# Mixture-of-experts stages: hidden rows computed as features x tokens, the first matrix streamed per tile

## The edit

The first matrix becomes the stationary operand, in six blocks of 128 features by two chunks of 96 or 97 rows, and the transposed tokens are streamed through it. The hidden rows come out as features x tokens, which is what the second matrix takes as its stationary operand; the stage `hT`, with its six transposes and two copies, goes away. The buffer for all first matrices is replaced by three slots, and SyncE loads the first matrix of each tile's expert ahead of the tile's rows. The second matrices stay resident. The banks of each stage are now double.

```diff
-        W1 = sb("w1_sb", [97, C, E0, FF])
+        W1S = sb("w1_slots", [97, W_SLOTS, C, FF])
...
-        ORDER_M = [("hT", 2), ("xT", 0), ("h", 1), ("y", 2)]
+        ORDER_M = [("xT", 0), ("h", 1), ("y", 2)]
...
-            sp.wait_ge(xg_written, 16 * TILES * (TOP0, TOP0 + TOP1)[layer])
-            for stage, i, r in m_steps(sp, layer, [("load", 0), ("store", 3)]):
+            E, tiles, t0 = LAYER[layer]
+            w1 = (w1_0, w1_1)[layer]
+            sp.wait_ge(r_done, layer + 1)
+            for stage, i, r in m_steps(sp, layer, [("weights", 0), ("load", 0), ("store", 3)]):
                 rows = bass.ds((i * UNROLL + r) * P, P)
-                if stage == "load":
+                if stage == "weights":
+
+                    e = sp.value_load(EID[0:1, bass.ds(i * UNROLL + r, 1)], min_val=0, max_val=E - 1)
+                    wait(sp, m_h_done, m_tiles(layer, i, r, 1 - W_SLOTS))
+                    slot = W1S[:, r % W_SLOTS]
+                    sp.dma_start(slot[0:96], w1[0:96, :, bass.ds(e, 1), :].rearrange("p c a f -> p c (a f)"))\
+                        .then_inc(w1_loaded[r % W_SLOTS], 16)
+                    sp.dma_start(slot[96:97, 1], w1[96:97, 1, bass.ds(e, 1), :].rearrange("p a f -> p (a f)"))\
+                        .then_inc(w1_loaded[r % W_SLOTS], 16)
+                elif stage == "load":
+                    if isinstance(i, int) and r == 0:
+                        sp.wait_ge(xg_written, 16 * TILES * (TOP0, TOP0 + TOP1)[layer])
                     wait(sp, m_xT_done, m_tiles(layer, i, r, -2))
                     sp.dma_start(XG_IN[r % 3], xg_dram[rows]).then_inc(xg_loaded[r % 3], 16)
...
                 elif stage == "h":
-                    e = expert(i, r)
+
+                    pe.wait_ge(w1_loaded[r % W_SLOTS], m_slot_loads(layer, i, r, W_SLOTS) * 32)
                     pe.wait_ge(m_xT_ready, this)
-                    wait(pe, m_act_ready, before)
-                    for b in range(2):
+                    wait(pe, m_act_ready, last_but_one)
+                    for k in range(FFK):
                         for c in range(C):
-                            mm = pe.matmul(PS[:, 2 + b, 0:HALF], XGT[k2][0:KC[c], c],
-                                           W1[0:KC[c], c, bass.ds(e, 1), b * HALF:(b + 1) * HALF]
-                                           .rearrange("p a f -> p (a f)"), start=c == 0, stop=c == C - 1)
+                            mm = pe.matmul(PS[:, 2 + 2 * k2 + k // 3, k % 3 * P:(k % 3 + 1) * P],
+                                           W1S[0:KC[c], r % W_SLOTS, c, k * P:(k + 1) * P], XGT[k2][0:KC[c], c],
+                                           start=c == 0, stop=c == C - 1)
                     mm.then_inc(m_h_done, 1)
-                elif stage == "hT":
-                    pe.wait_ge(m_act_ready, this)
-                    wait(pe, m_hT_ready_a, before)
-                    wait(pe, m_hT_ready_v, before)
-                    for k in range(FFK):
-                        mm = pe.transpose(PS[:, 4 + k // 3, (k % 3) * P:(k % 3 + 1) * P],
-                                          HID[k2][:, k * P:(k + 1) * P], ident)
-                    mm.then_inc(m_hT_done, 1)
...
                 elif stage == "h":
                     act.wait_ge(m_h_done, this)
-                    wait(act, m_hT_done, last_but_one)
-                    act.activation(HID[k2].rearrange("p (b f) -> p b f", b=2), PS[:, 2:4, 0:HALF], func)\
-                        .then_inc(m_act_ready, 1)
...
+                    act.activation(HIDT[k2].rearrange("p (b k) t -> p b (k t)", b=2),
+                                   PS[:, 2 + 2 * k2:4 + 2 * k2, 0:HALF], func).then_inc(m_act_ready, 1)
```

More of the change, by code:

```diff
@@ L53 @@
 ZERO_PARTS = 4
+W_SLOTS = 3
 EPS_LN = 1e-5
@@ L243, in build @@
         shared = area(FK * (3 * P + D))
-        HID = [shared[:, i * FF:(i + 1) * FF] for i in range(2)]
-        HIDT = [shared[:, (2 + i) * FF:(3 + i) * FF].rearrange("p (k t) -> p k t", k=FFK) for i in range(2)]
+        HIDT = [shared[:, i * FF:(i + 1) * FF].rearrange("p (k t) -> p k t", k=FFK) for i in range(2)]
         YG = [area(D) for _ in range(2)]
@@ L315, in zero_rows @@
                          ZERO[:, :].unsqueeze(1).broadcast_to([P, tiles, D])).then_inc(xg_zeroed, 16)
[L317 to L321, removed]
         def a_sync(sp):
@@ L346, in a_sync @@
                         e = u // 2 - 1
-                        load_expert(sp, e, w1_0, w2_0, loaded["experts0"])
+                        sp.dma_start(W2[:, e], w2_0[:, e]).then_inc(loaded["experts0"], 16)
         def a_tensor(pe):
@@ L764, in build @@
         xg_loaded = [sem(f"xg_loaded{i}") for i in range(3)]
+        w1_loaded = [sem(f"w1_loaded{i}") for i in range(W_SLOTS)]
         yg_stored = [sem(f"yg_stored{i}") for i in range(2)]
-        (m_xT_done, m_xT_ready, m_h_done, m_act_ready, m_hT_done, m_hT_ready_a, m_hT_ready_v, m_y_done,
-         m_y_ready) = sems("m_", "xT_done xT_ready h_done act_ready hT_done hT_ready_a hT_ready_v y_done y_ready")
-        ORDER_M = [("hT", 2), ("xT", 0), ("h", 1), ("y", 2)]
+        (m_xT_done, m_xT_ready, m_h_done, m_act_ready, m_y_done, m_y_ready) = sems(
+            "m_", "xT_done xT_ready h_done act_ready y_done y_ready")
+        ORDER_M = [("xT", 0), ("h", 1), ("y", 2)]
         LAYER = ((E0, NT0, 0), (E1, NT1, NT0))
@@ L796, in m_sync @@
         def m_sync(sp, layer):
-            _, tiles, t0 = LAYER[layer]
-            sp.wait_ge(xg_written, 16 * TILES * (TOP0, TOP0 + TOP1)[layer])
-            for stage, i, r in m_steps(sp, layer, [("load", 0), ("store", 3)]):
+            E, tiles, t0 = LAYER[layer]
+            w1 = (w1_0, w1_1)[layer]
+            sp.wait_ge(r_done, layer + 1)
+            for stage, i, r in m_steps(sp, layer, [("weights", 0), ("load", 0), ("store", 3)]):
                 rows = bass.ds((i * UNROLL + r) * P, P)
-                if stage == "load":
+                if stage == "weights":
[9 more added lines that the diff above has]
+                        sp.wait_ge(xg_written, 16 * TILES * (TOP0, TOP0 + TOP1)[layer])
                     wait(sp, m_xT_done, m_tiles(layer, i, r, -2))
@@ L809, in m_tensor @@
             E = LAYER[layer][0]
-            def expert(i, r):
-                return pe.value_load(EID[0:1, bass.ds(i * UNROLL + r, 1)], min_val=0, max_val=E - 1)
             pe.wait_ge(r_done, layer + 1)
             for stage, i, r in m_steps(pe, layer, ORDER_M):
-                before, this, k2 = m_tiles(layer, i, r), m_tiles(layer, i, r, 1), r % 2
+                before, this, last_but_one = (m_tiles(layer, i, r, n) for n in (0, 1, -1))
+                k2 = r % 2
                 if stage == "xT":
@@ L818, in m_tensor @@
                     pe.wait_ge(xg_loaded[r % 3], m_slot_loads(layer, i, r, 3) * 16)
-                    wait(pe, m_xT_ready, before)
+                    wait(pe, m_xT_ready, last_but_one)
                     for c in range(C):
-                        mm = pe.transpose(PS[0:96, 0, c * P:(c + 1) * P], XG_IN[r % 3][:, 96 * c:96 * c + 96], ident)
+                        mm = pe.transpose(PS[0:96, k2, c * P:(c + 1) * P], XG_IN[r % 3][:, 96 * c:96 * c + 96], ident)
                     mm.then_inc(m_xT_done, 1)
@@ L832, in m_tensor @@
                     mm.then_inc(m_h_done, 1)
-                elif stage == "hT":
+                elif stage == "y":
+                    e = pe.value_load(EID[0:1, bass.ds(i * UNROLL + r, 1)], min_val=0, max_val=E - 1)
                     pe.wait_ge(m_act_ready, this)
-                    wait(pe, m_hT_ready_a, before)
-                    wait(pe, m_hT_ready_v, before)
+                    wait(pe, m_y_ready, last_but_one)
                     for k in range(FFK):
-                        mm = pe.transpose(PS[:, 4 + k // 3, (k % 3) * P:(k % 3 + 1) * P],
-                                          HID[k2][:, k * P:(k + 1) * P], ident)
-                    mm.then_inc(m_hT_done, 1)
[L841 to L845, removed]
-                    for k in range(FFK):
-                        mm = pe.matmul(PS[:, 6, 0:D], HIDT[k2][:, k],
+                        mm = pe.matmul(PS[:, 6 + k2, 0:D], HIDT[k2][:, k],
@@ L858, in m_scalar @@
                     wait(act, m_h_done, last_but_one)
-                    act.activation(XGT[k2][0:96], PS[0:96, 0, 0:C * P].rearrange("p (c t) -> p c t", c=C),
+                    act.activation(XGT[k2][0:96], PS[0:96, k2, 0:C * P].rearrange("p (c t) -> p c t", c=C),
                                    ACT.Copy).then_inc(m_xT_ready, 1)
@@ L862, in m_scalar @@
                     act.wait_ge(m_h_done, this)
-                    wait(act, m_hT_done, last_but_one)
-                    act.activation(HID[k2].rearrange("p (b f) -> p b f", b=2), PS[:, 2:4, 0:HALF], func)\
-                        .then_inc(m_act_ready, 1)
-                elif stage == "hT":
-                    act.wait_ge(m_hT_done, this)
                     wait(act, m_y_done, last_but_one)
```

(20 more changed lines are left out.)

## The computation

```python
# layer 0: D = 192, F = 768, E = 8; xt is tokens x D
h = jax.nn.gelu(jnp.einsum('td,edf->etf', xt, W1) + b1[:, None, :], approximate=False)
y = jnp.einsum('etf,efd->etd', h, W2) + b2[:, None, :]
out = jnp.take_along_axis(y, routes[None, :, None], axis=0)[0] * prob_max[:, None]
# layer 1: E = 4, top 2
h = jax.nn.relu(jnp.einsum('btd,edf->ebtf', x, W1) + b1[:, None, None, :])
y = jnp.einsum('ebtf,efd->ebtd', h, W2) + b2[:, None, None, :]
ff = jnp.einsum('ebtd,bte->btd', y, combine)
```

## The kernel as it stood

| what | value |
|---|---|
| time, median of 3 runs | 1134.13 us (1131.5 to 1134.34) |
| the profiled execution: time, span | 1135.57 us, 1133.8 us |
| TensorE busy (PE), weight loads (PEld) | 858.1 us (76%), 683.6 us (60%) |
| VectorE, ScalarE, GpSimd busy | 483.5, 298.0, 343.8 us |
| first matrix, L829 | 174.8 us busy in 480 matmul records |
| second matrix, L847 | 127.0 us busy in 720 matmul records |
| transposes of the hidden rows, L838 | 50.6 us busy in 360 records |
| input transposes, L821 | 24.4 us busy in 120 records |
| DMA traffic | 58.29 MB, mean 51 GB/s |

### Profiler output for the unedited kernel

The page is one execution under the profiler, slowest core; times in us unless marked ns, Lnnn a source line. Parts: engine busy times, 40 slices in busy tenths (PEclk is TensorE's granted clock), DMA queues, the critical chain, the costliest instruction groups (busy, mean ns, idle before and its releaser), DMA issues.

```text
span 1133.8 us, 17717 instructions
## 1 busy us (share of the span) xinstructions
PE 858.1 (76%) x5418; PEld 683.6 (60%) x5419; DVE 483.5 (43%) x1489; ACT 298.0 (26%) x653; POOL 343.8 (30%) x520
## 2 busy tenths in 40 slices
PE   5887885079999598986998998896204999999600
PEld 4666663047788377764686777776202887788500
DVE  3664664201111479874566556664400111111155
ACT  1222221023232145442333333331000323232100
POOL 0443342500000444421445445442275000000174
PEclk9998997569999669886657668855555999999955
DMA  7436700111110423100000000000021111111033
GB/s 235 147 105 182 230 21 9 49 29 38 41 35 28 140 68 99 53 2 1 1 1 1 1 1 1 1 1 1 10 74 43 36 36 38 38 35 35 30 84 77
DMA packets 42594, 58.29 MB, mean 51 GB/s; under 512 B 5406, under 2 KB 34318, under 8 KB 42396
## 3 DMA queue, kind: packets, MB, share of 16 engines
q1 hardware_dynamic: 35196, 44.68, 13.4%
q0 software_dynamic: 4800, 9.59, 2.8%
q10 hardware_dynamic: 2528, 3.12, 1.0%
HBM read 36.07 MB, written 18.19 MB: 48 GB/s over the span
## 4 chain that ended last, share of the span: by engine, by line
PE 65%; DVE 11%; POOL 10%; issue 7%; ACT 3%; DMA 2%; ACTq 2%; SPq 0%; POOLq 0%; DVEq 0%
PE banks L829 15%; PE banks L847 10%; POOL tokens_by_expert L756 4%; PE banks L1378 4%; PE banks L838 4%; PE banks L357 3%; POOL scratch L1922 3%; PE banks L1462 3%; PE banks L368 3%; PE banks L1003 2%; PE banks L1405 2%; ACTq L498 2%; PE banks L1407 2%; PE banks L1488 2%; PE banks L1449 1%
## 5 line engine op out<-in xcount | busy, mean ns | idle before, releaser
L829 PE MATMUL banks<-w_sb,scratch 96*128 x480 | 174.8, 508 | 0.7 <-ACT scratch L859 0.4
L887 DVE TENSOR_TENSOR scratch<-banks,rows_sb 128x192 f32<-128x192 f32 x60 | 21.5, 358 | 261.3 <-PE banks L847 261.3
L847 PEld LDWEIGHTS banks<-w_sb,scratch 128*128 128x128 f32 x720 | 120.1, 190 | 17.8 <-issue 2.4
L847 PE MATMUL banks<-w_sb,scratch 128*128 x720 | 127.0, 326 | 1.6 <-DVE scratch L879 1.6
L829 PEld LDWEIGHTS banks<-w_sb,scratch 96*128 96x128 f32 x480 | 90.7, 199 | 53.9 <-issue 8.8
L1922 POOL DMA_INDIRECT scratch<-results_by_expert,slot_of x34 | 33.8, 996 | 213.5 <-DMA results_by_expert<-scratch 204.0
L821 PE MATMUL banks<-consts_sb,scratch 128*96 128x128 f32 x120 | 24.4, 287 | 80.2 <-DMA scratch<-tokens_by_expert 79.1
L864 ACT ACTIVATE scratch<-banks 128x768 f32<-128x768 f32 x60 | 48.7, 811 | 132.9 <-PE banks L829 132.9
L473 ACT ACTIVATE scratch<-banks 96x256 f32<-96x256 f32 (+3 forms) x117 | 42.0, 371 | 139.0 <-PE banks L363 71.7
L1558 ACT ACTIVATE scratch<-banks 96x256 f32<-96x256 f32 (+6 forms) x105 | 41.1, 396 | 135.9 <-PE banks L1364 47.2
L879 DVE COPY scratch<-banks 128x384 f32<-128x384 f32 x60 | 33.5, 558 | 99.2 <-PE banks L838 97.1
(11 more groups left out here) (257 smaller groups left out, 1616.0 us busy)
## 6 DMA issues: line engine op xcount, KB each, us to landing
w_sb<-in_w SPq DMA_DIRECT2D x24, 576.0 KB
scratch<-in_x_feat SPq DMA_DIRECT2D x16, 384.0 KB, 3.2
scratch<-tokens_by_expert SPq DMA_DIRECT2D x60, 96.0 KB, 1.9
results_by_expert<-scratch SPq DMA_DIRECT2D x60, 96.0 KB, 1.6
tokens_by_expert<-zero SPq DMA_DIRECT2D x4, 864.0 KB, 4.3
scratch<-scratch ACTq DMA_DIRECT2D x16, 168.0 KB, 2.4
tokens_by_expert<-zero SPq DMA_DIRECT2D x1, 2304.0 KB, 10.7
rows_sb<-in_rows SPq DMA_DIRECT2D x1, 1539.0 KB
```

The costliest lines, as they stand in the source:

```text
L829: mm = pe.matmul(PS[:, 2 + b, 0:HALF], XGT[k2][0:KC[c], c], W1[0:KC[c], c, bass.ds(e, 1), b * HALF:(b + 1) * HALF] .rearrange("p a f -> p ...
L847: mm = pe.matmul(PS[:, 6, 0:D], HIDT[k2][:, k], W2[:, bass.ds(e, 1), k].rearrange("p a d -> p (a d)"), start=k == 0, stop=k == FFK - 1)
```

## Timing with the edit

The kernel now needs 8.9% more time.

The kernel became slower: 1236.4 us median (1226.13 to 1240.37) against 1134.24, a ratio of 1.0886 with a 95% interval of 1.0814 to 1.0958. Nearly all of it is in the two expert stages. From the first input transpose to the start of the last record of the second matrix, the stages took 139.4 us (232.1 to 371.5) and 204.4 us (863.3 to 1067.7) before.

The account below looks back on a forecast made before the run. The token-row load behind the weights, not TensorE, was to set the expert stages' step: 5.6 against 5.41 us over some 57 steps adds 11 us, filling two pipelines about 4, giving 1149 us, range 1100 to 1200.

Parts of the forecast that it names:

- The removed transposes save 38 us: Both expert stages: dropping six hidden-row transposes takes 0.65 us off each TensorE step, alone 38 us over 60 tiles.
- 24 passes of 128 columns cost what 8 of 384 do: First matrix on TensorE: streamed columns stay the same, so 24 passes take about 2.6 us, against 2.59 before.
- The rows stand behind the weights and then set the step: SyncE's queue: token rows wait behind 590 KB of weights per tile; their load, not TensorE's 4.8 us, sets the step.
- They are ready 5.6 us after the step began: Token rows: landing 4.2 us after first issue, 5.3 after step began; register read, second descriptor and jump make it 5.6.
- So the step is 5.6 us: Expert stages: the late load makes each step 5.6 us against 5.41, +11 us over some 57 steps.
- the forecast of a slower kernel: Whole kernel: slower at 1149 us, chance 0.58, against 0.34 for faster and 0.08 for same.
- The clock only stretches the range: TensorE: repeated waits could lower its granted clock, 0.88 in an earlier stretch with short gaps; only stretches the range upward.

## Review

### Why the prediction was right in direction and wrong in size

The main cause of the slowdown is the place of the token rows in SyncE's order of issue: behind the register read, the issue and the 590 KB of the first matrix they arrive too late, TensorE waits for them, and after the waits its granted clock is lower. With the order of those two loads exchanged and all else kept, the kernel took 1097.8 us, for 1236.4 with the change and 1134.2 before.

- *The removed transposes save 38 us.* Right: 1134.2 to 1097.8 is 36.4, and the two expert stages shrank from 343.8 to 305.7 us, by 38.1, once the rows came in time.
- *24 passes of 128 columns cost what 8 of 384 do.* Right: 175.4 us of TensorE over the kernel against 174.8. With the change itself they show 224.1, but that is the lowered clock.
- *The rows stand behind the weights and then set the step.* Right in kind: TensorE waits for the rows, some 3 us in about every second step.
- *They are ready 5.6 us after the step began.* Too small; this is the first term that was mis-sized. In the trace of the change one step begins at 959.65 and the rows that stand behind the results of the step before it are there at 967.49, 7.8 us later. Reading the expert number into a register and working out the address took most of the 1.32 us between the issue of the store and that of the weights, where 0.3 was put in for this, the second descriptor and the loop together. The two issues of the weights took another 1.34 us ahead of the rows' own issue, and the rows then still needed 3.95 us: 5.3 us from the first issue to the landing, where the forecast had 4.2. With only a sixth of the weights' bytes the rows landed in 1.9 us and the kernel took 1135.3; with the register read taken away it took 1165.9.
- *So the step is 5.6 us.* The rule was wrong too, the other way. The rows asked for after one tile's results are used two steps later in TensorE's order, so two steps take the delay plus one step of TensorE: (7.84 + 4.85) / 2 = 6.34 us at full clock, not 7.84. Against 5.41 over 60 tiles that is about 56 us, 1190 us in all. The run in which useless passes kept the clock up took 1189.4; its steps took 6.52 us on average (378 us for 58 steps of both stages), so the rule comes near and is a little low. By the same rule the forecast 5.6 would have meant (5.6 + 4.85) / 2 = 5.2 us, a small gain on 5.41. So the forecast of a slower kernel was right by luck: the delay was put too small and the rule too harsh, and the two errors partly hid each other.
- *The clock only stretches the range.* This step failed, and it put the time outside the range of 1100 to 1200: the sum gave the lower clock nothing, and without its part the 1189.4 us lie inside. The granted clock in the second expert stage fell from 1.00 to 0.84; after waits of 2.82 and 3.32 us the next steps ran at a mean of 0.74 and 0.63, and a first matrix took 4.1 us for 2.7. Useless matmuls put ahead of the waits brought the clock of that stage to 1.00 and the time from 1236.4 to 1189.4 us. The page "TensorE: Matmul & The Clock Gate" of the Trainium skill, section "HAM oscillation — how this bites in real kernels", describes a loop that waits for a DMA in each turn and starts the next turn at the lower clock; this trace agrees, with 0.74 and 0.63, though here it is about every second turn that waits.

The sum as the runs show it: 1134.2 before, less 36.4 for the shorter TensorE step (1097.8), plus 91.6 for rows that come late at full clock (1189.4), plus 47.0 for the clock (1236.4). The 91.6 contains the useless passes as far as they did not fit into the waits, so the split between the last two is a bound: the clock's part is 47.0 or more.

The chain also explains why large loads hurt a small one: in the change the rows took 4.0 us to land, with the rows first 2.0. In the trace of the change the packets of one first matrix start between 963.55 and 966.35 us, and those of the rows behind it between 965.67 and 967.16. The page "DMA: Bandwidth & Descriptors" of the Trainium skill says, in its section "Queues, rings and completion order", that each DMA engine takes the descriptors of a ring in order; the packets and the two landings agree with it.

### What to carry to other kernels

When a stream is added to a queue, look first at what already stands on that queue and how much slack its landing has; issue the small load that somebody waits for next ahead of the large one that is wanted a step later. Count everything between a release and the load behind it (register reads, address arithmetic, each issue) as time in series, and draw the loop it closes: here it ran over two steps, so the delay is shared with one step of computation. A wait of TensorE in each turn can cost more than its own length, because the work after it can run at the lower clock; price it by the clock column of the windows, not by the idle time alone.

### What the runs showed of the hardware that was not expected

- Adding work without use made the kernel faster: about 65 us of TensorE passes were added (60 steps of 1.1 us) and the time fell by 47.0 us, with the granted clock of the second expert stage going from 0.84 to 1.00.
- On SyncE the read of one expert number, with the address made from it, took most of the 1.32 us between the end of one issue and the next, as long as the two issues of the weights behind it (1.34 us); with the expert fixed by the slot 1.15 us of this went away.
- Streaming 590 KB per tile beside a TensorE that never idled, at 153 to 166 GB/s, cost 2.6 us of 1097.8 in the medians, against a kernel that loads it for 6 of the 60 tiles only; that is within the spread of the runs.
